# Start of a four-layer graph network: the first graph's loads, the constants' queues and each engine's setup

**Profile.** The page is one execution under the profiler, slowest core; times in us unless marked ns, Lnnn a source line. Parts: engine busy times, 40 slices in busy tenths (PEclk is TensorE's granted clock), DMA queues, the critical chain, the costliest instruction groups (busy, mean ns, idle before and its releaser), DMA issues.

```text
span 3148.4 us, 65755 instructions
## 1 busy us (share of the span) xinstructions
PE 2902.6 (92%) x21620; PEld 2139.3 (68%) x21620; DVE 2375.6 (75%) x6234; ACT 2304.5 (73%) x5250; POOL 348.3 (11%) x362
## 2 busy tenths in 40 slices
PE   4899999999999999999999999999999999999995
PEld 2577666776666776666777666777666776666763
DVE  2677777787777787777787777787777787778773
ACT  2787777877777877777887777887777887777872
POOL 0111100111100111100111110111110111110100
PEclk9999999999999999999999999999999999999997
DMA  2222121222221222121222121222121122121110
GB/s 77 68 75 72 64 81 47 67 73 67 66 80 47 67 73 68 65 80 47 67 73 71 62 80 48 65 73 74 59 80 50 63 73 78 56 80 52 48 51 11
DMA packets 223938, 204.59 MB, mean 65 GB/s; under 512 B 82304, under 2 KB 199296, under 8 KB 223872
## 3 DMA queue, kind: packets, MB, share of 16 engines
q1 hardware_dynamic: 223872, 203.75, 20.2%
HBM read 103.03 MB, written 50.33 MB: 49 GB/s over the span
## 4 chain that ended last, share of the span: by engine, by line
PE 65%; ACT 18%; DVE 6%; issue 5%; POOL 3%; ACTq 1%; DVEq 0%; POOLq 0%
PE bank L1138 41%; PE bank L1132 17%; PE bank L1225 6%; ACT attend_probs L795 4%; ACT hs L734 3%; ACT hT L745 3%; POOL rstd L687 2%; ACT back_probs L768 2%; ACT row_scores L786 2%; DVE stats L892 2%; ACT ha L721 1%; DVE attend_probs L999 1%; DVE mv L897 1%; ACT elu_pos L774 1%; ACT elu_exp L775 1%
## 5 line engine op out<-in xcount | busy, mean ns | idle before, releaser
L989 DVE CUSTOM_DVE_ANT_0 row_scores<-bank,mask 128x512 f32<-128x512 f32 x1024 | 682.7, 688 | 265.0 <-issue 180.5
L786 ACT ACTIVATE row_scores<-row_scores,rowmin 128x512 f32<-128x512 f32 x1024 | 736.7, 722 | 36.7 <-DVE rowmin L989 36.7
L1132 PE MATMUL bank<-ident,row_scores 128*128 128x128 f32 x4096 | 556.3, 276 | 13.6 <-ACT row_scores L786 2.3
L1132 PEld LDWEIGHTS bank<-ident,row_scores 128*128 128x128 f32 x4096 | 460.5, 141 | 115.0 <-issue 52.3
L795 ACT COPY attend_probs<-bank 128x512 f32<-128x512 f32 x768 | 428.1, 589 | 82.5 <-PE bank L1132 63.2
L687 POOL TENSOR_TENSOR rstd<-veps,minus_half 128x4 f32<-128x4 f32 x128 | 130.4, 1019 | 2723.6 <-DVE veps L900 2723.6
L1138 PE MATMUL bank<-ks,qs 96*128 96x512 f16 x1024 | 355.6, 383 | 16.5 <-DVE attend_probs L999 7.2
L734 ACT ACTIVATE hs<-xs,norm_bias,rstd 128x256 f32<-128x256 f32 x384 | 200.2, 602 | 174.9 <-POOL norm_bias L690 174.9
L1138 PE MATMUL bank<-w_scored,hT 128*128 128x258 f32 x1024 | 271.0, 398 | 32.8 <-ACT wh L751 23.8
L1225 PE MATMUL bank<-attend_probs,values 128*32 128x128 f32 x8192 | 277.3, 276 | 0.0
L1138 PE MATMUL bank<-hT,ha 128*128 128x512 f32 x512 | 229.9, 602 | 31.8 <-ACT ha L721 31.8
(11 more groups left out here) (105 smaller groups left out, 4536.4 us busy)
## 6 DMA issues: line engine op xcount, KB each, us to landing
adj_in<-in_adj SPq DMA_DIRECT2D x32, 1024.0 KB, 5.5
qs<-head_parts SPq DMA_DIRECT2D x192, 128.0 KB, 2.4
ks<-head_parts SPq DMA_DIRECT2D x192, 128.0 KB, 2.7
x_new<-in_x SPq DMA_DIRECT2D x32, 512.0 KB, 3.8
head_parts<-hi SPq DMA_DIRECT2D x64, 256.0 KB, 2.1
head_parts<-lo SPq DMA_DIRECT2D x64, 256.0 KB, 2.4
adjc<-adjc SPq DMA_DIRECT2D x32, 512.0 KB, 3.3
adjT<-adjT SPq DMA_DIRECT2D x32, 512.0 KB, 2.9
```

Of the source, the lines that this page charges most:

```text
L786: nc.scalar.activation(row_scores[:, slot], row_scores[:, slot], ACT.Exp, scale=-1.0, bias=rowmin[:, gr, n:n + 1], accum_out=row_den[:, gr ...
L989: nc.vector.tensor_tensor_reduce(out=row_scores[:, slot_of(gr, hh, t)], in0=banks[bank_of["scores", gr, hh, t]][:, :], in1=mask[0][:, t], ...
L1132: last = nc.tensor.transpose(bank[:, t * P:(t + 1) * P], src(t), ident[:, :])
```

**Starting point.**

- median of 3 runs: 3149.98 us (3148.62 to 3150.45)
- the profiled execution: 3150.24 us, span 3148.4 us
- granted TensorE clock: 0.991
- busy share of the span: PE 92%, DVE 75%, ACT 73%, POOL 11%
- chain that ended last: PE 65%, ACT 18%, DVE 6%, issue 5%, POOL 3%

**Task.**

```python
# --- layer 0: graph attention ---
h = jnp.maximum(_layernorm(x, axis=-1), 0.0)
x = x + _L0_gnn_ref(h, adj, L0_gnn_W, L0_gnn_a)      # Wh = h @ W; scores Wh @ a1, Wh @ a2; softmax; elu
# --- layer 1: 8-head attention under the adjacency ---
h = jnp.maximum(_layernorm(x, axis=-1), 0.0)
x = x + _L1_gnn_ref(h, adj, Wq, bq, Wk, bk, Wv, bv, Wo, bo)
# --- layer 2: four edge types, vectors a0 to a3 ---
h = jnp.maximum(_layernorm(x, axis=-1), 0.0)
x = x + _L2_gnn_ref(h, adj, a0, a1, a2, a3)
# --- layer 3: graph attention, W transposed ---
h = jnp.maximum(_layernorm(x, axis=-1), 0.0)
x = x + _L3_gnn_ref(h, adj, L3_gnn_W, L3_gnn_a)
```

**Patch.** The first graph's rows and adjacency become SyncE's first two issues, and its pass skips them for graph 0. The ten loads of weights and scoring vectors move to ScalarE's queue and get a semaphore of their own (`weights_in`); the fourteen biases and edge vectors stay on SyncE's queue (`biases_in`). Each engine's setup is emitted ahead of the first step that needs it, through a small helper, `Once`. TensorE still transposes the weights ahead of its first pass.

```diff
@@ -373,12 +373,14 @@
             return Done(nc, ctx, order, *key)
 
 
-        consts_in = sem("consts_in")
+        weights_in = sem("weights_in")
+        biases_in = sem("biases_in")
         consts_made = sem("consts_made")
         consts_chain = sem("consts_chain")
         setup_filled = sem("setup_filled")
         setup_emptied = sem("setup_emptied")
-        setup_done = sem("setup_done")
+        scores_weighed = sem("scores_weighed")
+        bias_scaled = sem("bias_scaled")
         dve_chain = sem("dve_chain")
         pool_chain = sem("pool_chain")
         act_chain = sem("act_chain")
@@ -557,7 +559,8 @@
                 last = max(n for n in range(GROUPS * NT) if n % P_SLOTS == tile % P_SLOTS)
             return divmod(last, NT), int(tile < P_SLOTS)
 
-        CONST_DMAS = 5 + 1 + 4 + 2 + 2 * GROUPS + EDGE_TYPES * DC
+        WEIGHT_DMAS = 5 + 1 + 4
+        BIAS_DMAS = 2 + 2 * GROUPS + EDGE_TYPES * DC
 
         POOL_CONSTS = 1 + 2 + 2
 
...
+        def row_to_all(v, first, size):
+            return v[first:first + size].rearrange("(o d) -> o d", o=1).partition_broadcast(P).squeeze(1)
+
+        class Once:
+
+
+            def __init__(self, emit):
+                self.emit, self.pending = emit, True
+
+            def ahead_of(self, needed):
+                if needed and self.pending:
+                    self.pending = False
+                    self.emit()
 
         def run(engine, one_pass):
 
@@ -582,31 +599,26 @@
 
         @block.sync
         def _(sp):
-            def const(dst, src):
-                sp.dma_start(dst, src).then_inc(consts_in, 16)
-
-            def row(v, first, size):
-                return v[first:first + size].rearrange("(o d) -> o d", o=1).partition_broadcast(P).squeeze(1)
-
-            for k, w in enumerate((Wq, Wk, Wv, Wo, W3)):
-                const(raw_weight(k), w.rearrange("(c p) d -> p c d", p=P))
-            const(w0, W0.rearrange("(c p) e -> p c e", p=P))
-            const(src_bc[:, 0], row(a0_vec, 0, D))
-            const(dst_bc[:, 0], row(a0_vec, D, D))
-            const(src_bc[:, 1], row(a3_vec, 0, D))
-            const(dst_bc[:, 1], row(a3_vec, D, D))
-            const(bv_bc[:, :], row(bv, 0, D))
-            const(bo_bc[:, :], row(bo, 0, D))
+            def bias(dst, src):
+                sp.dma_start(dst, src).then_inc(biases_in, 16)
+
+
+            sp.dma_start(x_new[:, :, :], x_nodes[0]).then_inc(x_in.sem, 16)
+            sp.dma_start(adj_in[:, :, :], adj_rows[0]).then_inc(adj_landed.sem, 16)
+            bias(bv_bc[:, :], row_to_all(bv, 0, D))
+            bias(bo_bc[:, :], row_to_all(bo, 0, D))
             for f, b in enumerate((bq, bk)):
                 for gr in range(GROUPS):
-                    const(qk_bias[:, 2 * gr + f:2 * gr + f + 1],
-                          b[gr * P:(gr + 1) * P].rearrange("(p o) -> p o", o=1))
+                    bias(qk_bias[:, 2 * gr + f:2 * gr + f + 1],
+                         b[gr * P:(gr + 1) * P].rearrange("(p o) -> p o", o=1))
             for c, a in enumerate((e0, e1, e2, e3)):
                 for k in range(DC):
-                    const(edge_a[:, c, k:k + 1], a[k * P:(k + 1) * P].rearrange("(p o) -> p o", o=1))
+                    bias(edge_a[:, c, k:k + 1], a[k * P:(k + 1) * P].rearrange("(p o) -> p o", o=1))
 
             def one_pass(now):
                 for name, args in now.steps(SP_ORDER):
+                    if name in ("load_x", "load_adj") and isinstance(now.graph, int) and now.graph == 0:
+                        continue
                     if name == "load_x":
                         elu_added.wait(sp, now.graph - 1)
                         sp.dma_start(x_new[:, :, :], x_nodes[now.graph]).then_inc(x_in.sem, 16)
@@ -673,7 +685,8 @@
             for w in wh:
                 nc.gpsimd.memset(w[:, :, D + 2:D + 3], 1.0).then_inc(consts_made, 1)
             pool.wait_ge(consts_made, POOL_CONSTS)
-            pool.wait_ge(setup_done, 2)
+            bias_landed = Once(lambda: pool.wait_ge(biases_in, BIAS_DMAS * 16))
+            edge_free = Once(lambda: pool.wait_ge(setup_emptied, 5 * DC))
 
             def one_pass(now):
                 nonlocal links
@@ -681,6 +694,8 @@
                 pool.sem_clear(pool_chain)
                 for name, args in now.steps(POOL_ORDER):
                     graph = now.graph
+                    bias_landed.ahead_of(name == "add_bias")
+                    edge_free.ahead_of(name == "edge_clear")
                     if name == "rstd":
                         l, = args
                         moments_ready[l].wait(pool, graph)
@@ -711,10 +726,23 @@
 
         @block.scalar
         def _(act):
-            act.wait_ge(consts_in, CONST_DMAS * 16)
-
-            nc.scalar.mul(qk_bias[:, 0::2], qk_bias[:, 0::2], -QK_SCALE).then_inc(setup_done, 1)
-            act.wait_ge(setup_done, 2)
+            def weight(dst, src):
+                act.dma_start(dst, src).then_inc(weights_in, 16)
+
+            weight(w0, W0.rearrange("(c p) e -> p c e", p=P))
+            weight(src_bc[:, 0], row_to_all(a0_vec, 0, D))
+            weight(dst_bc[:, 0], row_to_all(a0_vec, D, D))
+            for k, w in enumerate((Wq, Wk, Wv, Wo, W3)):
+                weight(raw_weight(k), w.rearrange("(c p) d -> p c d", p=P))
+            weight(src_bc[:, 1], row_to_all(a3_vec, 0, D))
+            weight(dst_bc[:, 1], row_to_all(a3_vec, D, D))
+
+            def scale_query_bias():
+                act.wait_ge(biases_in, BIAS_DMAS * 16)
+                nc.scalar.mul(qk_bias[:, 0::2], qk_bias[:, 0::2], -QK_SCALE).then_inc(bias_scaled, 1)
+                act.wait_ge(bias_scaled, 1)
+
+            query_bias = Once(scale_query_bias)
 
             def scale_features(c):
                 for k in range(DC):
@@ -724,6 +752,7 @@
             def one_pass(now):
                 for name, args in now.steps(ACT_ORDER):
                     graph = now.graph
+                    query_bias.ahead_of(name == "hi")
                     if name == "relu":
                         l, = args
                         i, x = half_of(l), layer_input(l)
@@ -843,25 +872,30 @@
                 instruction.then_inc(dve_chain, 1)
                 dve.wait_ge(dve_chain, links)
 
-            dve.wait_ge(consts_in, CONST_DMAS * 16)
             dve.wait_ge(consts_made, POOL_CONSTS)
-            for k, dst in enumerate((wqT, wkT, wvT, woT, w3T)):
-                for c in range(DC):
-                    n = k * DC + c
-                    dve.wait_ge(setup_filled, n + 1)
-
-                    nc.vector.tensor_scalar(dst[:, c], banks[n % 2][:, 0:D], -QK_SCALE if dst is wqT else 1.0,
-                                            None, ALU.mult).then_inc(setup_emptied, 1)
-            dve.wait_ge(setup_emptied, 5 * DC)
-            for gi, w in enumerate((w0, w3T)):
-                for c in range(DC):
-                    for which, a in enumerate((dst_bc, src_bc)):
-                        last = nc.vector.tensor_tensor_reduce(out=(elu_pos, elu_exp)[which][:, gi * DC + c], in0=w[:, c],
-                                                              in1=a[:, gi], scale=1.0, scalar=0.0, op0=ALU.mult,
-                                                              op1=ALU.add,
-                                                              accum_out=w_scored[gi][:, c, which:which + 1])
-            last.then_inc(setup_done, 1)
-            dve.wait_ge(setup_done, 2)
+
+            def weights_setup():
+                dve.wait_ge(weights_in, WEIGHT_DMAS * 16)
+                for k, dst in enumerate((wqT, wkT, wvT, woT, w3T)):
+                    for c in range(DC):
+                        n = k * DC + c
+                        dve.wait_ge(setup_filled, n + 1)
+
+                        nc.vector.tensor_scalar(dst[:, c], banks[n % 2][:, 0:D], -QK_SCALE if dst is wqT else 1.0,
+                                                None, ALU.mult).then_inc(setup_emptied, 1)
+                dve.wait_ge(setup_emptied, 5 * DC)
+                for gi, w in enumerate((w0, w3T)):
+                    for c in range(DC):
+                        for which, a in enumerate((dst_bc, src_bc)):
+                            last = nc.vector.tensor_tensor_reduce(out=(elu_pos, elu_exp)[which][:, gi * DC + c], in0=w[:, c],
+                                                                  in1=a[:, gi], scale=1.0, scalar=0.0, op0=ALU.mult,
+                                                                  op1=ALU.add,
+                                                                  accum_out=w_scored[gi][:, c, which:which + 1])
+                last.then_inc(scores_weighed, 1)
+                dve.wait_ge(scores_weighed, 1)
+
+            weights_ready = Once(weights_setup)
+            value_bias = Once(lambda: dve.wait_ge(biases_in, BIAS_DMAS * 16))
 
             def by_tile(rows):
                 return rows.rearrange("p (h t) -> p t h", t=NT).unsqueeze(3).to_broadcast([P, NT, HPG, HD])
@@ -879,6 +913,8 @@
```

(8 more changed lines are left out.)

**Outcome.** The kernel needs nearly the same time, 0.15% less.

The changed kernel takes 3146.39 us (median of 20 runs, 3142.19 to 3148.68) against 3150.23 us (20 runs, 3148.62 to 3154.87). The ratio is 0.9985, with a 95% interval of 0.9978 to 0.9992: 3.8 us faster, with 2.5 to 6.9 us in the interval.

A forecast was written before the change was run, and what follows sets the result against it. TensorE, busy over most of the span, stays untouched; the start shifts the whole run. The projection comes 32.01 - 23.5 = 8.5 us earlier, less 0.5 for later weights: 8 us, or 3142 us; predicted 3141.8, range 3138.5 to 3145.

The forecast's parts named there:

- what leaves the path: Start, graph 0: statistics to relu run during the weights' transfer, transposition overlaps the setup's last reductions; projection 8.5 us earlier.
- a second queue moves issues and not bytes: Start, DMA: transfers already fill the engines (298 GB/s at share 0.90 for constants), so weights hardly land sooner.
- the landing of the weights: Start: weights land at about 14.5 us, 0.5 us later, which leaves 8 us of the 8.5 gained.
- 8 + 4.5 us for 3.93 MB: Start, DMA from 2 us on: 2.36 MB of constants compete with 1.57 MB of rows and adjacency.
- this ending as an alternative: Start: adjacency and biases push the weights' landing to 16.5 us, gain 6 us; no chance of its own given.
- that the gain of the start is still there at the end: Whole run: a chain of waits follows graph 0's first projection, so the start's gain shifts everything and remains at the end.
- the forecast of 8 us for the loop's head start: Whole run after the first projection: 8.5 us gained, less 0.5 us for later weights, shifts everything by 8 us.

**Why the prediction was right in direction and too large.**

**The main cause of the gain.** The kernel is faster because its first projection no longer waits for the statistics, relu and transposition of graph 0 behind the setup: statistics and relu run while the weights arrive, the transposition beside the setup's last reductions. It starts at 25.61 us instead of 32.01, 6.4 us earlier (6.25 us in a second pair of traces), and the last graph's first head transfer, at the loop's end, still comes 7.7 us earlier (7.1 in the second pair). In the median only 3.8 us of this are left at the end of the kernel (5.6 in a later series): in the first pair of traces the last 150 us, at a lower granted clock, took 4.0 us of it.

**Right: what leaves the path.** The prediction said that rows land first, that the stretch from statistics to relu hides behind the weights, and that the transposition overlaps the last reductions. The traces show statistics at 5.75 us, relu at 9.72 and the transposition at 22.72 beside reductions that end at about 25.5. It also said that a second queue moves issues and not bytes. The Trainium skill, page "DMA: Bandwidth & Descriptors", section "Issuing engines are not separate DMA queues", states that transfers issued by different engines run on the same 16 DMA engines and interleave; the trace agrees, with the DMA share near 1 and 306 to 353 GB/s from 8 to 14 us on two queues.

**Wrong in size: the landing of the weights.** The prediction took 8 + 4.5 us for 3.93 MB and put the landing at 14.5 us, 0.5 us later than before. They landed at 16.19, 2.2 us later: from about 2.3 us on that is 3.93 MB in 13.9 us, 283 GB/s, a rate below the 295 GB/s that its sum makes for the constants and well below the 350 for rows and adjacency. The prediction compared this with 13.99 us, but that was not set by bytes: in the kernel before, 2 GB/s were moved from 10 to 12 us, and the last to arrive were eight edge vectors of 0.5 KB. A semaphore of their own frees the weights from these loads; the rows and the adjacency, which now share the engines with the weights, used that up. With the first adjacency loaded only behind the weights they landed at 13.71; with only its transposing transfers held back, at 15.85. So loading the adjacency ahead cost 2.5 us, a small part of it (0.3 us) by the transposing transfers. The gain at the first projection was 6.4 us instead of 8.0. The prediction had named this ending as an alternative (a landing at 16.5 us, a gain of 6), and by itself it would give 3149.98 - 6.4 = 3143.6 us, still inside its range.

**Wrong: that the gain of the start is still there at the end.** This is the step that fails most. The loop keeps the gain: 7.7 us at the last graph's first head transfer in the first pair of traces, 7.1 us in the second. The end, the last 150 us in which the last graphs leave the pipeline, need not. In the first pair the last 150 us took 147.2 us before and 151.2 us after, with the same instructions: the granted clock was 1.00 against 0.92 in their first 40 us and 0.82 against 0.80 behind, and the two stretches took 2.7 and 1.3 us longer. That took 4.0 of the 7.7 us and left 3.7. The end of the changed kernel is not longer by itself: in a second pair of executions of the unaltered kernels the clock was 0.96 and 0.82 in both, the ends took 149.2 and 149.1 us, and the whole difference of the spans was 7.2 us. With TensorE's gaps filled by transpositions whose result nobody reads, in both kernels, the clock there was 1.00 and the end took 141.3 and 141.2 us. The prediction treated the end as a constant that both kernels share; it is work whose length depends on which stretches TensorE runs at 2.4 and which at 1.2 GHz (in the first trace of the kernel before, TensorE was idle from 3071.3 to 3077.6 us and the granted clock was 0.50 from 3075 to 3080; it was 1.00 from 3085 to 3090, with TensorE busy throughout), and it moved by 2 us for each of the unaltered kernels.

The Trainium skill, page "TensorE: Matmul & The Clock Gate", section "What's actually happening", states that the throttled clock is the default and that activity releases it; the trace agrees, since 0.82 became 1.00 in the same stretch once its gaps were filled.

**The clock works in the start, too.** The head start grew from 6.4 us at the first projection to 7.9 us when the second graph's rows were loaded. In the first pair of traces the same four matmuls of the first layer's projection took 2.06 us before and 1.11 us after:

```profile
36.37 2.06 PE L1138 MATMUL bank<-w_scored,hT 128*128 128x258 f32 x4 [0.56 <-ACT wh L751]
...
29.97 1.11 PE L1175 MATMUL bank<-w_scored,hT 128*128 128x258 f32 x4 [0.56 <-ACT wh L780]
```

The profile's clock column reads 1.00 for both and can't tell them apart. In the traces with filled gaps the same matmuls took 1.11 us at a granted clock of 1.00 and 2.06 us at 0.50, so TensorE was at its full clock by then in the changed kernel and not in the other. In the second pair they took 1.11 us in both kernels, and the head start grew less, from 6.25 to 6.9 us at the second graph's rows. That the forecast of 8 us for the loop's head start is near the measured 7.1 to 7.7 is luck: the clock in the start, for which the prediction had no term, gave back part of what the late weights took.

**What stays open.** The medians differ by 3.8 us over the first 20 runs of each and by 5.6 us in later ones (3153.02 against 3147.40), both below the head start of 7. The two traced pairs give 3.7 and 7.2 us, so the traces span what the medians show, but no trace was taken of the other executions. Compared at the same mean granted clock, the later runs of the two kernels differ by 6.1 to 7.9 us (at 0.987 by 6.9, 10 runs against 3; at 0.990 by 6.1, 2 against 6). The median differs less because 7 of the 11 runs of the changed kernel had a mean clock of 0.989 or 0.990, with the longer times, and only 4 of the 20 of the kernel before. In an earlier series 10 of 16 runs of the kernel before had it, so the mix changes from series to series; whether the change has a part in it is not shown. The mean clock alone doesn't tell it: of the later runs of the changed kernel, those with a mean granted clock of 0.990 took 3147.6 us on average (6 runs) and those with 0.987 took 3145.6 us (3 runs). Presumably the full clock has to fall on the stretches that set the time; that was not traced. The parts of the change (the order of the loads, the second queue, the setup emitted later) were not run one by one; that the later setup opens the gain is read from the traces.

**What to carry to other kernels.**

Setup that fewer steps wait for can move the whole pipeline, and this loop, in which TensorE is nearly always busy, passed the head start on almost unchanged (7.9 us at its start, 7.7 at its end). Judge such a change from the traces at the loop's end as well as from the total: here the start and the end leave TensorE idle, and their length hangs on the granted clock. Loads pulled ahead on DMA engines that are nearly full delay the others, on another queue too: the adjacency ahead cost the weights 2.5 us here, so put first only what is needed first (the rows, not the adjacency). Idle TensorE work in the gaps was worth more than the change itself: 6 to 10 us of the last 150, where the change gave 3.8 and 5.6 us in all.

**What the runs showed that was not expected.**

- Some four hundred and fifty idle transpositions in the start and in the end made the kernel before 13.1 us faster (3153.72 us, its median beside those runs, to 3140.62 us), over three times the 3.8 us that the change gave.
- With the first adjacency loaded only behind the weights, its conversion on GpSimd (1.89 us from 19.43) met VectorE's reductions over two SBUF operands: the first took 1.38 us instead of 0.41 and ended at 21.6 us, 0.3 us behind the conversion. The Trainium skill, page "SBUF — State Buffer", section "SBUF: two separate sides", states that a VectorE operation with two SBUF inputs and a GpSimd operation that reads SBUF take turns on a shared pair of ports, and that the later one waits until the other has ended; the trace agrees with these numbers.
